# Sorting token numbers in place of token rows for the expert tiles

### Which function is being tuned?

```python
def reference(x, W_qkv, b_qkv, W_out, b_out, router_weight, correction_bias, w_gate, w_up, w_down, sw_gate, sw_up, sw_down):
    # x: (4, 2048, 256) float32; 16 heads of 16; 8 experts, inner width 128, 2 of 8 per token
    xn = _layernorm(x, axis=-1)
    ...
    # attention on xn
    slopes = 2.0 ** (8.0 * arange(0, -16, -1) / 16)
    q, k, v = split of (xn @ W_qkv.T + b_qkv) into heads
    scores = einsum('bhqd,bhkd->bhqk', q, k) / sqrt(16) - slopes * |pos_q - pos_k|
    s = softmax(scores) @ v, heads joined, @ W_out.T + b_out
    ...
    # gate: experts on xn
    scores = sigmoid(xn @ router_weight.T)
    choice = scores + correction_bias
    # of two groups of four experts the one with the larger sum of its two best; the two best in it
    comb = weights of the two chosen experts, normalised to sum 1, zero elsewhere
    y = (silu(xn @ w_gate[e]) * (xn @ w_up[e])) @ w_down[e]     for every e
    routed = sum over e of comb[:, e] * y[e]
    shared = (silu(xn @ sw_gate) * (xn @ sw_up)) @ sw_down
    return x + s * silu(routed + shared)
```

### What was edited?

In place of the row of 1 KB, GpSimd scatters the token's number, repeated 16 times (64 bytes, as float), to the token's two places in a DRAM list named order. Only that list is zeroed in tokens_stage, in one store; the 36 stores of zeros to xs are gone, as is xs. Each of the 64 groups of 128 tokens waits, before its pair of scatters, until the attention has come to a given chunk, evenly spread from 12 to 64% of the first batch. Then the list is read in two loads, turned by two transposes on TensorE (at chunks 309 and 315) and copied to integers by VectorE. Each expert tile gathers its rows from xn by two indirect loads of 128 rows, in place of one plain load of 256 rows. Empty places hold number 0 and gather row 0. The expert tiles are placed from 72 to 318% of a batch's columns (50 to 340 before), the mixing from 323 to 393% (345 to 393 before), and the fetches for the mixing are paced by the attention's chunks too.

Small context lines and the declarations of semaphores and inputs are cut from the diff.

```diff
--- before.py
+++ after.py
@@ -44,10 +44,13 @@
 WROW = WGU + D
-FF_FROM, FF_TO = 50, 340
+FF_FROM, FF_TO = 72, 318
+NUMBER = 16
+SORT_FROM, SORT_TO = 12, 64
 PREFIX_AT = 24
+ORDER_AT = (309, 315)
 FF_AT = {"turn": 0, "take": 1, "gate": 3, "up": 4, "tanh": 5, "hid": 6, "down": 8, "y": 9}
-MIX_FROM, MIX_TO = 345, 393
+MIX_FROM, MIX_TO = 323, 393
 BIAS = 1 + 3 * HD
@@ -232,6 +235,7 @@
         "starts": np.tile(np.arange(TILES_IN, dtype=np.float32)[None] * TILE_IN, (P, 1)),
+        "ids": np.tile(np.arange(B * S, dtype=np.float32).reshape(NBLK * TT, P).T[:, :, None], (1, 1, NUMBER)),
         "lane": np.arange(P, dtype=np.float32).reshape(P, 1),
@@ -326,7 +330,7 @@
         idle = r.sb("idle", [P, 1])
-        zero = r.sb("zero", [P, 1024])
+        zero = r.sb("zero", [P, SLOTS_IN // P * NUMBER])
         stat, logits = keep["stat"], keep["logits"]
@@ -451,9 +454,8 @@
                 sp.wait_ge(zeroed, 1)
+                sp.dma_start(keep["order"].rearrange("(p k) o -> p (k o)", p=P), zero[:]).then_inc(zeros_out, 16)
                 for j in range(NBLK):
-                    for n in range(j * NZ // NBLK, (j + 1) * NZ // NBLK):
-                        sp.dma_start(keep["xs"].rearrange("(p k) d -> p (k d)", p=P)[:, 1024 * n:1024 * (n + 1)], zero[:]).then_inc(zeros_out, 16)
                     if j + 3 < NBLK:
@@ -846,6 +848,9 @@
     mix_due = lambda c: fresh(MIX_FIRST, MIX_GAP, NBLK * TT, c)
+    chunk_at = lambda columns: next(c for c, end in enumerate(ENDS) if end >= columns) + 1
+    sort_at = lambda t: chunk_at((SORT_FROM * NT + (SORT_TO - SORT_FROM) * t) * BATCH // (100 * NT))
+    fetch_at = lambda t: chunk_at(MIX_FIRST + (t - 4) * MIX_GAP)
     gate_all = keep["gate_all"]
@@ -872,7 +877,10 @@
-        rows_in = r.sb("rows_in", [P, 2, TT, D])
+        fetched = r.sb("fetched", [P, 4, 2, D])
+        ids = r.sb("ids", [P, NT, NUMBER])
+        order = fetched[:].rearrange("p n k d -> p (n k d)")[0:TILES_IN, :].rearrange("i (k o) -> i k o", o=NUMBER)
+        row_of = r.sb("row_of", [P, 2, TILES_IN], I32)
         ident = r.sb("ident", [P, P])
@@ -954,7 +961,7 @@
         v_rows = keep["values"].rearrange("(j p q) k -> j p (q k)", p=P, q=TT)
-        pairs = rows_in[:].rearrange("p n t d -> p (n t d)").rearrange("p (n k d) -> p n k d", n=4, d=D)
+        pairs = fetched[:]
         PRODUCTS = [(c, wp, xp) for c in range(DC) for wp, xp in ((0, 0), (0, 1), (1, 0))]
@@ -1032,19 +1039,12 @@
             def _(pool):
-                rows_of = lambda j: keep["xn"][j * TB:(j + 1) * TB, :].rearrange("(t p) d -> p t d", p=P)
                 index = lambda ap: bass.IndirectOffsetOnAxis(ap=ap, axis=0)
-                def load_rows(j):
-                    pool.dma_start(rows_in[:, j % 2], rows_of(j)).then_inc(rows_loaded[j % 2], 16)
-
-                def sort_rows(j):
-
-                    pool.wait_ge(rows_loaded[j % 2], 16 * (j // 2 + 1))
-                    for t in range(TT):
-                        for n in range(2):
-                            nc.gpsimd.indirect_dma_start(keep["xs"], index(keep["place"][:, n, j * TT + t:j * TT + t + 1]),
-                                                         rows_in[:, j % 2, t, :], None).then_inc(sorted_out[j % 2], 16)
+                def sort_tile(t):
+                    pool.wait_ge(expd, sort_at(t))
+                    for n in range(2):
+                        nc.gpsimd.indirect_dma_start(keep["order"], index(keep["place"][:, n, t:t + 1]), ids[:, t, :], None).then_inc(sorted_out, 16)
@@ -1052,8 +1052,8 @@
                         pool.wait_ge(ff_turned, i - 1)
-                    src = keep["xs"][i * TILE_IN:(i + 1) * TILE_IN, :].rearrange("(t p) d -> p t d", p=P)
-                    pool.dma_start(xs[:, i % 2], src).then_inc(xs_in[i % 2], 16)
+                    for t in range(2):
+                        nc.gpsimd.indirect_dma_start(xs[:, i % 2, t, :], None, keep["xn"], index(row_of[:, t, i:i + 1])).then_inc(xs_in[i % 2], 16)
@@ -1062,6 +1062,7 @@
+                    pool.wait_ge(expd, fetch_at(t))
                     if t > 3:
@@ -1071,17 +1072,16 @@
                 nc.gpsimd.drain().then_inc(v_ones, 1)
-                load_rows(0)
                 pool.wait_ge(routed, 1)
-                for j in range(NBLK):
-                    if j + 1 < NBLK:
-                        if j > 0:
-
-                            pool.wait_ge(sorted_out[(j + 1) % 2], 16 * 2 * TT * ((j + 1) // 2))
-                        load_rows(j + 1)
-                    sort_rows(j)
-                for n in range(2):
-                    pool.wait_ge(sorted_out[n], 16 * 2 * TT * (NBLK // 2))
+                for t in range(NT):
+                    sort_tile(t)
+                pool.wait_ge(sorted_out, 16 * 2 * NT)
+                halves = keep["order"].rearrange("(i n k) o -> n i k o", n=2, k=P)
+                for t in range(2):
+                    if t > 0:
+                        pool.wait_ge(order_turned, t)
+                    pool.dma_start(order, halves[t]).then_inc(order_in, 16)
+                pool.wait_ge(order_ready, 1)
                 load_tile(0)
@@ -1148,10 +1148,16 @@
+                def turn_order(t):
+                    if t == 0:
+                        pe.wait_ge(loaded, 64)
+                    pe.wait_ge(order_in, 16 * (t + 1))
+                    pe.transpose(TY[:, t * TILES_IN:(t + 1) * TILES_IN], order[:, :, 0], ident[0:TILES_IN, 0:TILES_IN]).then_inc(order_turned, 1)
+
                 def turn_tile(i):
...
                         pe.wait_ge(loaded, 64)
-                    pe.wait_ge(xs_in[i % 2], 16 * (i // 2 + 1))
+                    pe.wait_ge(xs_in[i % 2], 32 * (i // 2 + 1))
                     if i > 0:
@@ -1189,6 +1195,8 @@
                                 prefixes()
+                            if b == 0 and c in ORDER_AT:
+                                turn_order(ORDER_AT.index(c))
                             for i in ff_due("turn", NC * b + c):
@@ -1280,6 +1288,10 @@
                                            op0=ALU.mult, op1=ALU.subtract).then_inc(xT_ready, 1)
+
+                def take_order():
+                    dve.wait_ge(order_turned, 2)
+                    v.tensor_copy(row_of[:].rearrange("p t i -> p (t i)"), TY[:, 0:2 * TILES_IN]).then_inc(order_ready, 1)
@@ -1434,6 +1446,8 @@
                             next(routing, None)
+                        if b == 0 and c == ORDER_AT[1]:
+                            take_order()
                         if c == READ_AT[h]:
@@ -2699,7 +2713,7 @@
             "xn": scratch("xn", (B * S, D), F32),
-            "xs": scratch("xs", (SLOTS_IN, D), F32),
+            "order": scratch("order", (SLOTS_IN, NUMBER), F32),
             "ys": scratch("ys", (SLOTS_IN, D), F32),
```

More of the change, by code:

```diff
@@ L397, in tokens_stage @@
         ALL_LOADED = 16 * len(loads)
-        NZ = SLOTS_IN * D // 1024 // P
         x_rows = a["x"].rearrange("b s d -> (b s) d")
@@ L469, in _ @@
                 sp.wait_ge(w_stored, 32 * E)
-                sp.wait_ge(zeros_out, 16 * NZ)
+                sp.wait_ge(zeros_out, 16)
                 sp.wait_ge(shift_out, 16 * NBLK)
@@ L933, in attend_stage @@
         step, counted = r.sem("step"), r.sem("counted")
-        rows_loaded = [r.sem(f"rows_loaded{n}") for n in range(2)]
-        sorted_out = [r.sem(f"sorted_out{n}") for n in range(2)]
+        sorted_out, order_in, order_turned, order_ready = r.sem("sorted_out"), r.sem("order_in"), r.sem("order_turned"), r.sem("order_ready")
         w_in = [r.sem(f"w_in{n}") for n in range(3)]
@@ L948, in attend_stage @@
         per_choice = lambda t: t.unsqueeze(2).broadcast_to([P, NT, E])
-        route_loads = [(lower[:], a["lower"]), (starts[:], a["starts"]), (lane[:], a["lane"]),
+        route_loads = [(lower[:], a["lower"]), (starts[:], a["starts"]), (lane[:], a["lane"]), (ids[:], a["ids"]),
                        (earlier[:].bitcast(U16), a["earlier"]), (every[:].bitcast(U16), a["every"]),
```

### What does the profiler show before the change?

The page is one execution under the profiler, slowest core; times in us unless marked ns, Lnnn a source line. Parts: engine busy times, 40 slices in busy tenths (PEclk is TensorE's granted clock), DMA queues, the critical chain, the costliest instruction groups (busy, mean ns, idle before and its releaser), DMA issues. The chain is left out here.

```text
span 2467.8 us, 41386 instructions
## 1 busy us (share of the span) xinstructions
PE 2034.8 (82%) x15925; PEld 709.6 (29%) x15926; DVE 976.9 (40%) x2299; ACT 1823.3 (74%) x2142; POOL 546.6 (22%) x577
## 2 busy tenths in 40 slices
PE   2788867666799999999999999999999997788565
PEld 1344442111122223222222332222224221111154
DVE  4666638211133334333333443333335333444255
ACT  2566645556798888888888888888888888888510
POOL 0222220666201111111111111111111104555022
PEclk7899987878899999999999999999999999999788
DMA  9666763454323335332333443333335323443286
GB/s 312 225 226 224 245 211 74 150 161 147 92 69 95 97 86 135 96 94 75 98 93 94 117 113 90 86 84 93 97 88 134 98 64 85 116 113 95 64 282 216
DMA packets 206568, 316.62 MB, mean 128 GB/s; under 512 B 82000, under 2 KB 148048, under 8 KB 206112
## 3 DMA queue, kind: packets, MB, share of 16 engines
q1 hardware_dynamic: 166048, 197.50, 28.9%
q0 software_dynamic: 31872, 108.03, 14.3%
q10 hardware_dynamic: 8448, 8.39, 1.0%
HBM read 196.12 MB, written 125.83 MB: 130 GB/s over the span
## 5 line engine op out<-in xcount | busy, mean ns | idle before, releaser
L1226 ACT ACTIVATE probs_att<-SC_att 128x1024 f32<-128x1024 f32 (+10 forms) x1776 | 1578.8, 956 | 293.0 <-PE SC_att L1116 199.9
L1139 PE MATMUL O_att<-probs_att,V_att 128*32 128x512 f32 (+6 forms) x8192 | 954.4, 535 | 20.5 <-DVE probs_att L1252 18.2
L1116 PE MATMUL SC_att<-Q_att,K_att 64*128 64x512 f16 (+6 forms) x4332 | 653.8, 341 | 237.6 <-ACT probs_att L1226 176.7
L1252 DVE TENSOR_TENSOR probs_att<-probs_att,decay_att 128x128 f32<-128x128 f32 x1024 | 293.3, 291 | 1100.8 <-ACT probs_att L1226 1041.4
L1116 PEld LDWEIGHTS SC_att<-Q_att,K_att 64*128 64x128 f16 (+1 forms) x4332 | 183.5, 94 | 1134.0 <-ACT probs_att L1226 858.6
L1139 PEld LDWEIGHTS O_att<-probs_att,V_att 128*32 128x32 f32 x8192 | 167.7, 110 | 252.2 <-issue 203.3
L1061 POOL DMA_DIRECT2D ys<-ys_att x72 | 51.4, 714 | 743.1 <-DVE ys_att L1299 743.1
L1056 POOL DMA_DIRECT2D xs_att<-xs x72 | 53.1, 738 | 454.7 <-PE TY_att L1160 440.9
L1068 POOL DMA_INDIRECT rows_in_att<-ys,place x128 | 125.7, 982 | 114.4 <-DVE gate_all L1308 80.6
L1046 POOL DMA_INDIRECT xs<-rows_in_att,place x128 | 124.2, 970 | 39.6 <-issue 39.6
L584 POOL TENSOR_TENSOR parts_tok<-qk_tok,parts_tok 128x512 f16<-128x512 f32 x64 | 75.9, 1195 | 238.8 <-ACT parts_tok L604 238.8
(11 more groups left out here) (160 smaller groups left out, 1352.4 us busy)
## 6 DMA issues: line engine op xcount, KB each, us to landing
K_att<-k_stack SPq DMA_DIRECT2D x128, 256.0 KB
Q_att<-q_stack SPq DMA_DIRECT2D x128, 256.0 KB
xs<-zero_tok SPq DMA_DIRECT2D x36, 512.0 KB, 4.8
xs_att<-xs POOLq DMA_DIRECT2D x72, 256.0 KB, 3.1
ys<-ys_att POOLq DMA_DIRECT2D x72, 256.0 KB
k_stack<-parts_tok SPq DMA_DIRECT2D x96, 128.0 KB
q_stack<-parts_tok SPq DMA_DIRECT2D x96, 128.0 KB
x_raw_tok<-in_x SPq DMA_DIRECT2D x16, 512.0 KB, 6.1
```

The source lines that it names most:

```text
L1116: mm = pe.matmul(SC[:, c % SLOTS, at:at + x1 - x0], K[par][side or 0][rows, k * P:(k + 1) * P], Q[par][rows, x0:x1], start=True, stop=True)
L1139: mm = pe.matmul(O[VW * g:VW * (g + 1), par, col:col + width * len(mine)], V[par][:, k, :], spans[:, j0:j0 + BPB * (len(mine) - 1) + 1:BPB ...
L1226: nc.scalar.activation(probs[chunk.step % DEPTH][:, chunk.base:chunk.base + chunk.width], SC[:, c % SLOTS, start:start + chunk.width], ACT ...
L1252: v.tensor_tensor(diag, diag, decay[:, chunk.head, :], ALU.mult).then_inc(faded, 1)
```

### How fast was the old version?

| what | value |
|---|---|
| time, median of 3 runs | 2466.74 us (2466.15 to 2472.15) |
| profiled execution: its own time | 2469.53 us |
| its span | 2467.8 us |
| PE busy | 2034.8 us, 82% of the span |
| ACT busy | 1823.3 us, 74% |
| DVE busy | 976.9 us, 40% |
| POOL busy | 546.6 us, 22% |
| DMA queues, moved | 316.62 MB, mean 128 GB/s |
| first and last exponential of the attention start at | 369.5 us, 2312.3 us |
| row scatters to xs start from | 433.6 to 633.5 us |
| loads of expert tiles start from | 637.6 to 1987.8 us |
| mixing starts from | 2064.6 to 2285.1 us |

### What was expected?

The prediction took attention to be set by ScalarE's exponentials, with TensorE close behind. Gains of 45 us (sorting) and 3 us (zero stores), less 10 us (experts), net 38 us: 2429 us, 2388 to 2464 us 8 times in 10.

### What happened to the run time?

Run time went down by 4.1%.

The change makes the kernel faster: 2366.51 us (2352.8 to 2376.64, 10 runs) against 2469.44 us (2459.39 to 2478.02, 10 runs) before, a ratio of 0.9586 with a 95% interval of 0.956 to 0.9613. The prediction was 2429 us, 2388 to 2464: the direction holds, and the gain is 103 us where 38 were forecast, outside the range. The profiled execution's own time is 2368.41 us, its span 2366.8 us.

What follows compares the result with a forecast made beforehand.

Steps and rivals of the forecast that it cites:

- 45 us gained while the rows are sorted: Sorting stretch, 432 to 617 us: ScalarE's idle time largely goes; 45 us credited, with narrow heads and some slow clock remaining.
- 3 us from the zero stores: First stage: 36 zero stores of 512 KB overlap a stage whose queues are not full; 3 us gained.
- 10 us lost to denser experts: Expert stretch: about 11 tiles more, at least 18 us, partly given back by the places left; 10 us lost.
- its cause, the bytes: Sorting stretch: less DMA traffic, rows of 64 bytes, not 1 KB, none read back, behind the 45 us credited.
- the mixing, which had no term: Mixing: the forecast's sum has no entry for it; routing and the last stage were said to stay.
- a ceiling of 66: Sorting stretch: at 11% idle, ScalarE's 105.5 us would take 119 us, not 185; at most 66 us gained.
- The strongest way to the slower side: Sorting and experts: stops from descriptor count stay, gathers add more, experts cost 18 us and more; about 2490 us; slower 0.10.
- the pacing of the change: Sorting: scatters are paced over half of the first batch; mentioned without a size of its own.
- The estimate of 1.7 us a tile: Expert stretch: gate and up alone take 119.3 us for 72 tiles, 1.7 us each, 18 us in all at least.

### Why was the prediction right in direction and far too small?

**The main cause.** While GpSimd issues indirect DMAs in an unbroken row, TensorE's matmuls are reported late, whatever waits for them wakes up late, and the attention stands; the change breaks the rows up. With the numbers scattered as after but without pacing the kernel took 2508.2 us, 142 us more than after; released eight at a time it took 2439.6 us, 73 us more. The kernel before, rows of 1 KB and zero stores and all, with only the pacing and the new places took 2382.82 us: 84 us less than the kernel before in the same series (2466.95), and 16 more than after. So all but some 16 of the 103 us came with the order of the work, not with the bytes.

**What failed.** The forecast was 45 us gained while the rows are sorted, 3 us from the zero stores, 10 us lost to denser experts: 38 us net, with both gains put down to less traffic. The direction held, and not by luck, since the idle time that it pointed to was there and went. But its cause, the bytes, was worth 18 us there. The term for the sorting was too small, 82 us; the mixing, which had no term, gave 35 us; the zero stores gave 15; the experts cost 28. The rest of the attention cost 6 us, the stage behind it 2.5 less, which makes the 101 us between the traces.

How a stop looks in the kernel before. Its timeline, cut (start us, busy us, engine, instruction, idle before it and what ended it; SPq is the queue of SyncE):

```profile
595.83 0.39 PE L1116 MATMUL SC_att<-Q_att,K_att 64*128 64x512 f16 x2
...
596.75 0.39 PE L1116 MATMUL SC_att<-Q_att,K_att 64*128 64x512 f16 x2 [0.53 <-issue]
596.76 0.96 POOL L1046 DMA_INDIRECT xs<-rows_in_att,place  x1 [0.30 <-issue]
...
597.07 1.06 PE L1139 MATMUL O_att<-probs_att,V_att 128*32 128x512 f32 x8
...
598.03 0.96 POOL L1046 DMA_INDIRECT xs<-rows_in_att,place  x1 [0.30 <-issue]
598.71 0.57 SPq L982 DMA_DIRECT2D weighted<-out_att  x1
599.33 0.66 SPq L984 DMA_DIRECT2D sums<-out_att  x1
600.03 0.44 SPq L974 DMA_DIRECT2D V_raw_att<-values  x1
600.72 0.79 POOL L1039 DMA_DIRECT2D rows_in_att<-xn  x1 [1.74 <-DMA xs<-rows_in_att,place]
600.76 1.02 ACT L1226 ACTIVATE probs_att<-SC_att 128x1024 f32<-128x1024 f32 x1 [4.07 <-remote]
```

The scores for the next exponential stand as done at 596.22. ScalarE starts at 600.76, 1.8 us after the last scatter of the row has ended (598.03 + 0.96). SyncE issues its transfers all the while. In the unpaced kernel the scores for the exponential at 492.43 were made at 445.05, and this is what came between:

```profile
445.05 0.45 PE L1115 MATMUL SC_att<-Q_att,K_att 64*128 64x320 f16 x2 [1.72 <-ACT probs_att L1233]
445.42 1.08 PE L1138 MATMUL O_att<-probs_att,V_att 128*32 128x256 f32 x8
...
464.43 0.81 ACT L1233 ACTIVATE probs_att<-SC_att 128x768 f32<-128x768 f32 x1 [19.44 <-remote]
465.27 0.29 DVE L1259 TENSOR_TENSOR probs_att<-probs_att,decay_att 128x128 f32<-128x128 f32 x1 [19.96 <-ACT probs_att L1233]
465.36 0.14 PEld L1115 LDWEIGHTS SC_att<-Q_att,K_att 64*128 64x128 f16 x3 [19.74 <-issue]
465.39 0.56 PE L1115 MATMUL SC_att<-Q_att,K_att 64*128 64x128 f16 x3 [18.89 <-ACT probs_att L1233]
...
492.43 1.11 SPq L975 DMA_DIRECT2D K_att<-k_stack  x2
492.43 0.70 ACT L1233 ACTIVATE probs_att<-SC_att 128x640 f32<-128x640 f32 x1 [27.19 <-remote]
```

VectorE and TensorE answer the exponential's end (465.24) within 0.15 us, in the midst of the row of scatters. TensorE works two chunks ahead, so the matmuls at 465.39 are for the exponential at 523.34, and those for 492.43 stand as done at 445.5, 47 us before ScalarE and SyncE, both waiting for them, start in the same instant. What is late is what TensorE reports. The trace keeps when each semaphore rose. Here are the two that TensorE raises after each group of matmuls, SC_att for scores and O_att for weighted sums, matched to the groups in order:

```
rose at    since the last   group                    matmuls
486.81     22.40            O_att, from 442 us        8
492.41      5.60            SC_att, from 445 us       2
514.92     22.51            O_att, from 445 us        8
523.32      8.40            SC_att, from 465 us       3
545.72     22.40            O_att, from 466 us        8
554.12      8.40            SC_att, from 493 us       3
576.52     22.40            O_att, from 494 us        8
582.12      5.60            SC_att, from 524 us       2
```

That is 2.8 us for every matmul, in order, against about 0.13 us in the trace (1.08 us for the eight from 445.42). So TensorE's matmuls are counted off one by one, and an exponential waits for all that stand before its own. When the row of scatters is over, the backlog goes at once: in the kernel before, after 598.99, two chunks of scores and eight matmuls of O_att are reported from 600.74 to 600.88. By the trace the eight alone took TensorE 1.06 us, and they are reported in 0.10, so at least there the work had been done and only its report was late. Such stops are the waits of ScalarE that the profile calls "remote", since what it waits for stands as done long before: 77.3 us in 26 times over the attention before, 9.1 us in 3 times after. They grow with the row: rows of two leave hardly any, rows of eight 2 to 5 us, the sixteen scatters that end the kernel before's sorting its longest, 9.4 us at 637.2, and 128 in a row most of 165 us. Why TensorE's reports wait on these DMAs no run shows.

Each step of the forecast:

- *ScalarE idles while the rows are sorted, and the change gives this back*: right, and the largest term. It was sized at 45 us, from a ceiling of 66, because the heads are narrow and the slow clock was not held to go altogether. The columns from 6 to 40% gave 82 us. The ceiling itself was reached: the exponentials that the kernel before starts from 432 to 617 us took 186 us there and 116 after, and ScalarE's idle time in that window fell to 10%. Another 13 us lay behind the window, up to 637 us, with the last sixteen scatters. The granted clock rose from 0.81 and 0.76 to 0.97: around the stops, in which TensorE had little to do, it had been at 1.2 GHz for 38 and 48% of the time, worked out from these means. The stops of 49.5 us (370 to 620 us) went to 2.0, and ScalarE's waits for scores fell from 59.8 us to 36.0 as well.
- *It gives it back because rows shrink from 1 KB to 64 bytes*: wrong in its weight. With rows of 1 KB, paced, 6 to 64% took 276.9 us; with numbers, paced, 259.0; with rows in groups of eight, as before, 337.6. The pacing with the new places is 61 us of that, the numbers 18. And the small payload alone, in the order of before, took 2539.27 us, 72 more than the kernel before.
- *The strongest way to the slower side: the stops come from the number of descriptors, so they stay*: half right. They do not come from the bytes. But the number alone does not make them: 128 scatters of 128 descriptors each cost 66 us more by eight than two at a time. The forecast named the pacing of the change and gave it no term. The paced scatters are not free either: some 24 us, by the unpaced kernel, whose columns from 12 to 64%, with its scatters over, took 204.0 us against 227.8.
- *The experts, packed closer, cost 10 us net*: too little. 72 to 318% took 44.6 us more. Of that 32.6 us come with the closer packing (plain loads, new places) and 12.0 us with the gathers. The places that the experts leave gave back 16.3 us at 318 to 345%, and nothing at 50 to 72%, where the scatters now run: 28 us net. The estimate of 1.7 us a tile counted gate and up alone; 32.6 us for 11 tiles more, and 16.3 us back for 5.5 tiles fewer, are some 3 us a tile (an estimate from these figures).
- *The mixing had no term*. It was the largest omission: 345 to 400% took 35.4 us less. There too GpSimd issued indirect DMAs, two for each of 64 groups in 48% of a batch, most of them run together in rows of four to eight; spread over 70% nearly all leave in twos. With the old density put back at the new place the kernel took 2397.52 us, 31 us more than after, with seven remote stops (14.9 us) that after has not. That it is the fetches and not VectorE's products, which stand closer too, is argued from these stops and not shown by a run. The trace of the kernel before had a sign of it: TensorE's granted clock was 0.94 to 0.95 from 2063 to 2313 us, against 1.00 in the expert stretch.
- *3 us from the 36 zero stores, since the queues of the first stage are not full*: it was 15 us. With the zero stores put back the first exponential started at 369.4 us, without them at 354.3. Between 61 and 356 us VectorE had waited 10 times, 22.9 us, on loads of x that are issued from the same queue, behind those stores; from 61 to 340 us of the kernel after this is one wait of 15.8 us. The 7 us between them and the granted clock, which from 123 to 309 us went from 0.94 to 0.98, are what the traces show; the rest of the 15 us is not broken down. A mean share of 0.69 did not say that no load is late.

The Trainium skill, "SBUF — State Buffer", section "SBUF: two separate sides", says that within the engine side only the port pair that GpSimd and VectorE share causes contention, and that TensorE and ScalarE never wait on anyone. By that rule a row of scatters could hold up VectorE at most. This case's runs show something else beside it: in the unpaced kernel ScalarE was busy 14.64 of the 165 us of the scatters and TensorE 19.62. Whether ports have a part in that, no run here shows.

The Trainium skill, "DMA: Bandwidth & Descriptors", section "Specifications", puts line rate at 512 bytes or more and warns of read-modify-write below. Such a cost does not show here: at equal pacing the stretch with scatters of 64 bytes was 18 us shorter than that with rows of 1 KB, which are also read first. No run takes the 64 bytes against 512.

### What carries over to other kernels?

Look at what GpSimd does when every engine is idle at once on "remote" or "issue": indirect DMAs issued back to back held up whatever waits for TensorE here, with 64 bytes a row and with 1 KB. Release them in twos, tied to the progress of the main work, and spread them as wide as the dependences allow (one at a time was not tried); a smaller payload without pacing can cost more than it saves, since it takes away the pauses. And lay two traces side by side by work done: one table then gives every term of the sum, those that nobody had thought of among them. Where a wait ends on nothing that the profile names, look for when the semaphore rose.

### What was not expected of the hardware?

- 128 scatters of 64 bytes by 128, 1.3 us apart, all but halt the core: single exponentials after 27.19, 30.21 and 29.88 us of idle time, at 15 GB/s. TensorE's matmuls are reported at one in 2.8 us there, so a gap is the price of the ten or eleven matmuls that lie between two exponentials. Signals from ScalarE to VectorE and TensorE pass within 0.15 us in the same stretch, in the kernel before SyncE goes on issuing, and all late wake-ups looked at hang on a matmul of TensorE. Why matmuls is not settled. Each run here lists a span and a granted clock, so each was recorded by the profiler, and no run shows whether its recording of the matmuls has a part in this.
- Pauses decide, not the total. Two in a row, mostly with gaps of 0.5 to 3.8 us between the pairs, stopped ScalarE hardly at all (three remote waits in the whole attention, the longest, 4.0 us, behind seven gathers in a row for the first tiles, and some 24 us in all for 128 scatters); eight in a row stopped it for 2.4 to 5.3 us nearly every time, and the clock fell with it to 0.85.
- Gathering 256 rows by two indirect loads of 128 cost 12 us over 72 tiles against plain loads (1190.7 and 1178.7 us from 72 to 318%), although GpSimd has idle time there.
